# First attention of a decoder layer: the causal mask moves from a TensorE matmul to a VectorE add

## The chip, the cores and the metric

The kernel runs on one core of a Trainium2 chip. The time is device time in microseconds (us) of one execution. Five engines work in parallel and meet only at semaphores: TensorE (PE), VectorE (DVE), ScalarE (ACT), GpSimd (POOL) and SyncE (SP), which issues the DMAs. Each engine takes its own instructions in the order in which they are written, so an instruction that waits holds back everything behind it on its engine.

## The reference

Sixteen batches of 56 tokens with 256 features pass through one decoder layer: a causal self-attention with 16 heads of 128, a second causal attention over a latent context, and a mixture of experts, each with a residual sum and a layer norm. The change touches the first attention alone:

```
scores  = einsum('bhse,bhme->bhsm', q, k) * scale
scores  = where(causal, -1e9, scores)
pattern = softmax(scores, axis=-1)
out     = einsum('bhse,hde->bsd', einsum('bhsm,bhme->bhse', pattern, v), W_O)
```

## The kernel before

The first attention goes head by head: a **step** s (0 to 15) is one head for all 16 batches. Four steps make a **group**; group 0 is written out and also carries the preparation of the second attention, groups 1 to 3 are a loop. The 16 score blocks of 56x56 of a head lie in one PSUM bank, `b_s`: 8 slots of 64 columns, each with one batch in rows 0 to 55 and one in rows 64 to 119, so that one instruction on 120 partitions x 448 elements handles a whole head.

What each engine does in step s, in the order of its queue:

- **PE**: `qk(s)`, the projections of the head as four blocks of six matmuls: queries and keys of the first half of the batches (here c0Q and c0K), then of the second half (c1Q and c1K). They alternate between two banks `b_qk`, so c1Q waits for the copy of c0Q out of its bank (L422, `qk_evac`), and so on. Then `transposes(s-1)` of the probabilities of the head before (it waits for POOL's `pn_ready`), `scores(s)`, and `pv(s-1)`, the product with the values. `scores(s)` first writes the mask into the whole bank with one bf16 matmul of an identity (L998), and then accumulates 16 fp32 products onto it (L1008, recorded as 32 instructions). In the first step of a group (i=0) `values(g)` follows, eight blocks into two banks `b_vo` (block j=2 and each later one waits for the copy, L498, of the block two before), and then `project(g-1)`, the output projection of the group before. In the last group the parts of `project` follow the last step directly, after a wait for the split weights `w_lo[O_]`.
- **ACT**: the four copies `evac_qk` (L422), with casts of weights (L407) between them; `evac_pT(s-1)` (L427); in steps i=2 and i=3 one more cast of weights (V or O); then `exp(s)` (L432), which waits for `sub_done`; `evac_z_hi(s-1)` (L438); in i=0 the eight copies of values (L498); and then the next step.
- **DVE**: `center(s)`: the row maximum out of `b_s` (L684) and the difference of scores and maximum out of `b_s` into the SBUF tile `prob` (L688); `row_sums(s)` (L694, L696), which waits for the exponential; `evac_z_lo(s-1)` (L701). In group 0 the preparation comes behind: splits of weights in step 0 (L653), and `expand_keys` (L722) eight times in step 1 and four times in steps 2 and 3.
- **POOL**: the low halves of weights, `w_l` (L325), and `norm(s)` (L318), which makes `probn` from `prob` and waits for DVE's reciprocal. After group 0 it clears the tile `v2` (L350).

Of the kernel before, what the change touches and what calls it, by code (L numbers as in the profile page):

```python
# [5 lines left out]
ALU = mybir.AluOpType  # L6
ACT = mybir.ActivationFunctionType
AX_X = mybir.AxisListType.X
# [5 lines left out]
NB, S, D = 16, 56, 256  # L14
N = NB * S
P = 128
# [5 lines left out]
SLOT = 64  # L22
ROWS = SLOT + S
# [17 lines left out]
def build(nc, x, xT, weights, ctxT, wk, wv, w2, b1, b2, out):  # L41
    with ExitStack() as ctx:
        def sb(name, shape, dt=F32):
            return ctx.enter_context(nc.sbuf_tensor(name, shape, dt))

        def ps(name, shape):
            return ctx.enter_context(nc.psum_tensor(name, shape, F32))

        def sem(name):
            return ctx.enter_context(nc.semaphore(name))  # L50
# [9 lines left out]
        qT = sb("qT", [P, N])  # L60
        kT = sb("kT", [P, N])
        v = sb("v", [P, PAIRS, G * E])
        prob = sb("prob", [P, 8, SLOT])
        probn = sb("probn", [P, 8, SLOT])
        pT = sb("pT", [P, PAIRS, SLOT])
        mx = sb("mx", [P, 8])
# [6 lines left out]
        ident_b = sb("ident_b", [P, P], BF16)  # L73
        mask = sb("mask", [P, 8, SLOT], BF16)
        hmask = sb("hmask", [P, HG])
        still = sb("still", [P, 512], BF16)
# [62 lines left out]
        b_s = b_st[:, 0, :]  # L139
        b_t = b_st[:, 1, :]  # L140
        b_z = ps("b_z", [P, 2, 512])
# [9 lines left out]
        zeroed, consts, still_zero = sem("zeroed"), sem("consts"), sem("still_zero")  # L151
# [2 lines left out]
        w_hi = [sem(f"w_hi{m}") for m in range(4)]  # L154
        w_lo = [sem(f"w_lo{m}") for m in range(4)]
        qk_ready, qk_evac = sem("qk_ready"), sem("qk_evac")
        s_ready, max_done, sub_done = sem("s_ready"), sem("max_done"), sem("sub_done")
        exp_done, sum_done, recip_done, pn_ready = (
            sem("exp_done"), sem("sum_done"), sem("recip_done"), sem("pn_ready"))
        t_ready, pt_ready = sem("t_ready"), sem("pt_ready")  # L160
# [489 lines left out]
        def _(dve):  # L650
# [29 lines left out]
            def center(s, first=False):  # L680

                dve.wait_ge(s_ready, s + 1)
                scores = b_s[0:ROWS, :].rearrange("p (a m) -> p a m", m=SLOT)[:, :, 0:S]
                dve.tensor_reduce(mx[0:ROWS, :], scores, AX_X, ALU.max).then_inc(max_done, 1)  # L684
                dve.wait_ge(max_done, s + 1)
                if not first:
                    dve.wait_ge(pn_ready, s)
                dve.tensor_tensor(prob[0:ROWS, :, 0:S], scores,  # L688
                                  mx[0:ROWS, :].unsqueeze(2).broadcast_to([ROWS, 8, S]),
                                  ALU.subtract).then_inc(sub_done, 1)  # L690

            def row_sums(s):
# [33 lines left out]
            def group(g, first=False):  # L726
                for i in range(G):
                    s = g * G + i
                    begin = first and i == 0
                    center(s, begin)  # L730
                    row_sums(s)
                    if not begin:
                        evac_z_lo(s - 1, (i - 1) % G)
                    if begin:
                        for h in range(2, G):
                            for m in (Q_, K_):
                                split_lo(m, qk_cols(m, h), h + 1)
                        for n, (lo, hi, src, rows) in enumerate((
                                (ctx_hl, ctx_hl, ctx_raw, slice(XL, 2 * XL)),
                                (wk_l, wk_h, wk_raw, slice(0, P)), (wv_l, wv_h, wv_raw, slice(0, P)))):  # L740
                            dve.wait_ge(ctx_hi, n + 1)
                            dve.tensor_tensor(lo[rows], src[rows], hi[rows].bitcast(F32),
                                              ALU.subtract).then_inc(ctx_lo, 1)
                    if first:
                        if i == 1:
                            dve.wait_ge(consts, 14)
                        for n in ctx_uses(i):
                            expand_keys(n)
                    if i == 0 and not first:
                        add_o(g - 1)  # L750
# [196 lines left out]
        def _(pe):  # L947
# [46 lines left out]
            def scores(s, first=False):  # L994

                if not first:
                    pe.wait_ge(sub_done, s)
                pe.matmul(b_s.rearrange("p (a m) -> p a m", m=SLOT)[:, :, 0:S], ident_b[:], mask[:, :, 0:S],  # L998
                          start=True, stop=False, skip_group_check=True)

                for t, c, r in ((t, c, r) for t in range(4) for c in range(2) for r in range(2)):
                    b = 4 * t + 2 * r + c
                    if b == 0:
                        pe.wait_ge(qk_evac, s * 4 + 2)
                    if b == NB // 2:
                        pe.wait_ge(qk_evac, s * 4 + 4)
                    cols = slice(b * S, (b + 1) * S)
                    mm = pe.matmul(b_s[SLOT * r:SLOT * r + S, t * P + SLOT * c:t * P + SLOT * c + S],  # L1008
                                   qT[:, cols], kT[:, cols], start=False, stop=True, skip_group_check=True)
                mm.then_inc(s_ready, 1)  # L1010

            def pv(s, i, g, first=False):
# [56 lines left out]

            pe.wait_ge(still_zero, 1)  # L1070
            for _ in range(WARM_UP):
                pe.matmul(b_z[:, 0, :], still[:, 0:P], still[:], start=True, stop=True)

            def group(g, first=False):


                for i in range(G):
                    s = g * G + i
                    begin = first and i == 0
                    if first:  # L1080
                        qk(s, i, begin, between=lambda c: [latent_keys(n) for n in ctx_uses(i)[c:c + 1]])
                    else:
                        qk(s, i, begin)
                    if begin:
                        pe.wait_ge(consts, 7)
                        pe.wait_ge(zeroed, 2)
                    else:
                        transposes(s - 1)
                    scores(s, begin)
                    if i == 0:  # L1090
                        if not first:
                            pv(s - 1, G - 1, g - 1)
                        values(g)
                        if not first:
                            project(g - 1)
                    else:
                        pv(s - 1, i - 1, g, first and i == 1)
# [325 lines left out]
```

## Time and profile before

| what | value |
|---|---|
| time, median of 3 runs | 315.8 us (315.03 to 318.35) |
| time of the profiled execution | 315.39 us |
| its span, first to last instruction | 313.2 us |
| PE busy | 292.8 us, 93% of the span |
| DVE busy | 152.5 us, 49% |
| ACT busy | 155.3 us, 50% |
| POOL busy | 94.9 us, 30% |
| mean granted TensorE clock | 0.994 of full speed |

The sum in the prediction is made against the profiled execution's 315.39 us, of which 2.2 us lie outside its span. A busy share says how much of the span an engine had an instruction in work, and not whether the end of the program waits for that engine. The first attention takes the span from its start to about 218 us, the rest belongs to the second attention and the experts, where nothing is changed.

### The profile page before, as it was taken

What the parts mean: (1) busy time and instruction counts of PE and PEld (TensorE: products, weight loads), DVE (VectorE), ACT (ScalarE), POOL (GpSimd) and SP (SyncE); (2) the same over time, 40 slices, a digit from 0 to 9 for tenths busy, and PEclk for the clock granted to TensorE, in tenths of its full rate; (3) what the DMA queues carried; (4) which work ended last, traced back from release to release, by engine and by line L of the source; (5) the groups of instructions that cost most, each with busy time, mean ns of one, the idle gap of its engine ahead of it and who ended that gap; (6) DMA issues with size and microseconds to landing.
All of it is one profiled execution on the core that took longest, in us unless ns stands there. A gap on an engine that the chain in (4) does not pass through costs nothing.

```text
span 313.2 us, 8099 instructions
## 1 busy us (share of the span) xinstructions
PE 292.8 (93%) x3377; PEld 248.1 (79%) x3377; DVE 152.5 (49%) x306; ACT 155.3 (50%) x321; POOL 94.9 (30%) x118
## 2 busy tenths in 40 slices
PE   7999999799999999999999999999887687999993
PEld 3778988579988887998888898889865466787782
DVE  3660799900244340114444031444968998566565
ACT  3575776331257753046764205775554656634341
POOL 6010447700036620014641001662342345310111
PEclk9999999979999999999999999999999999999999
DMA  6991000340000150000033000002000000000011
GB/s 186 247 321 48 3 2 3 101 170 2 0 2 2 69 203 0 2 0 2 2 124 148 0 2 2 2 2 70 0 2 0 2 2 3 0 2 2 0 66 52
DMA packets 8927, 14.47 MB, mean 46 GB/s; under 512 B 3008, under 2 KB 6592, under 8 KB 8896
## 3 DMA queue, kind: packets, MB, share of 16 engines
q1 hardware_dynamic: 8896, 14.00, 13.5%
q8 instruction: 26, 0.43, 0.6%
q14 instruction: 5, 0.04, 0.0%
HBM read 13.08 MB, written 0.92 MB: 45 GB/s over the span
## 4 chain that ended last, share of the span: by engine, by line
PE 69%; DVE 16%; ACT 4%; issue 3%; POOL 3%; DMA 2%; SPq 1%; POOLq 0%; ACTq 0%; DVEq 0%
PE b_vo L953 28%; PE b_qk L953 20%; DVE k L722 4%; PE b_z L1023 4%; PE b_st L1008 4%; PE b_z L953 3%; PE b_st L953 2%; DMA xraw<-xT 2%; DVE mx L868 2%; DVE raw L875 2%; PE b_st L989 2%; DVE rs L857 1%; PE b_st L1219 1%; PE b_vo L1274 1%; POOL raw L382 1%
## 5 line engine op out<-in xcount | busy, mean ns | idle before, releaser
L325 POOL TENSOR_TENSOR w_l<-raw,w_h 128x256 fp32r<-128x256 f32 (+1 forms) x50 | 47.8, 964 | 92.8 <-ACT w_h L407 92.4
L953 PE MATMUL b_qk<-xt_h,w_h 128*128 128x448 f32 x128 | 48.4, 378 | 0.9 <-DVE xt_l L787 0.9
L953 PE MATMUL b_qk<-xt_h,w_l 128*128 128x448 f32 x128 | 46.9, 367 | 0.0
L953 PE MATMUL b_qk<-xt_l,w_h 128*128 128x448 f32 x128 | 46.9, 367 | 0.0
L684 DVE TENSOR_REDUCE mx<-b_st 120x8 f32<-120x448 f32 x16 | 9.9, 622 | 58.7 <-PE b_st L1008 58.7
L422 ACT COPY qT<-b_qk 128x448 f32<-128x448 f32 x32 | 17.2, 538 | 38.4 <-PE b_qk L953 37.5
L709 DVE TENSOR_TENSOR acc<-b_vo,acc 128x512 f32<-128x512 f32 (+1 forms) x16 | 10.0, 624 | 51.5 <-PE b_vo L953 51.5
L953 PE MATMUL b_vo<-w_h,z_h 128*128 128x256 f32 x112 | 31.6, 283 | 0.3 <-POOL w_l L325 0.3
L318 POOL TENSOR_TENSOR probn<-prob,rinv 120x448 f32<-120x448 f32 x16 | 15.2, 952 | 53.4 <-DVE rinv L696 53.4
L953 PE MATMUL b_vo<-w_l,z_h 128*128 128x256 f32 x112 | 31.3, 280 | 0.0
L953 PE MATMUL b_vo<-w_h,z_l 128*128 128x256 f32 x112 | 31.3, 280 | 0.0
L498 ACT COPY v<-b_vo 120x512 f32<-120x512 f32 x32 | 18.7, 588 | 20.8 <-PE b_vo L953 20.7
L953 PE MATMUL b_vo<-w_h,xt_h 128*120 128x512 f32 x64 | 26.4, 412 | 2.2 <-ACT v L498 2.2
L407 ACT CAST w_h<-raw 128x256 fp32r<-128x256 f32 (+1 forms) x58 | 27.7, 489 | 0.0
L953 PEld LDWEIGHTS b_qk<-xt_h,w_h 128*128 128x128 f32 x128 | 24.0, 188 | 4.5 <-issue 1.1
L953 PE MATMUL b_vo<-w_h,xt_l 128*120 128x512 f32 x64 | 26.0, 407 | 0.0
L953 PE MATMUL b_vo<-w_l,xt_h 128*120 128x512 f32 x64 | 25.9, 405 | 0.0
L953 PEld LDWEIGHTS b_qk<-xt_l,w_h 128*128 128x128 f32 x128 | 24.0, 188 | 2.2
L953 PEld LDWEIGHTS b_qk<-xt_h,w_l 128*128 128x128 f32 x128 | 24.0, 188 | 1.9
L432 ACT ACTIVATE prob<-prob 120x448 f32<-120x448 f32 x16 | 9.3, 579 | 30.1 <-DVE prob L688 30.1
L361 POOL TENSOR_TENSOR rstd<-veps,neg_half 128x2 f32<-128x2 f32 (+1 forms) x12 | 7.9, 660 | 47.4 <-DVE veps L770 47.3
L422 ACT COPY kT<-b_qk 128x448 f32<-128x448 f32 x32 | 17.1, 534 | 10.3 <-PE b_qk L953 10.1
(165 smaller groups left out, 638.9 us busy)
## 6 DMA issues: line engine op xcount, KB each, us to landing
raw<-weights SPq DMA_DIRECT2D x18, 512.0 KB, 4.0
xraw<-xT SPq DMA_DIRECT2D x2, 448.0 KB, 4.9
acc<-x SPq DMA_DIRECT2D x1, 896.0 KB, 6.0
raw<-weights SPq DMA_DIRECT2D x2, 384.0 KB, 8.0
out<-acc SPq DMA_DIRECT2D x3, 256.0 KB, 2.2
ctx_raw<-ctxT SPq DMA_DIRECT2D x2, 238.0 KB, 8.2
raw<-weights SPq DMA_DIRECT2D x2, 128.0 KB, 3.2
av<-wk SPq DMA_DIRECT2D x1, 128.0 KB, 6.3
```

The source lines that it names most:

```text
L318: pool.tensor_tensor(probn[0:ROWS, :, 0:S], prob[0:ROWS, :, 0:S], rinv[0:ROWS, :].unsqueeze(2).broadcast_to([ROWS, 8, S]), ALU.mult).then_ ...
L325: pool.tensor_tensor(cols(w_l), cols(raw), cols(w_h).bitcast(F32), ALU.subtract).then_inc(w_lo[m], 1)
L407: act.copy(cols(w_h), cols(raw)).then_inc(w_hi[m], 1)
L422: act.copy(dst[:, (n // 2) * HALF:(n // 2 + 1) * HALF], b_qk[n % 2][:, 0:HALF]).then_inc(qk_evac, 1)
L432: act.activation(prob[0:ROWS, :, 0:S], prob[0:ROWS, :, 0:S], ACT.Exp, scale=ATTN_SCALE).then_inc(exp_done, 1)
L498: act.copy(v[0:ROWS, j, :], b_vo[j % 2][0:ROWS, :]).then_inc(v_evac, 1)
L684: dve.tensor_reduce(mx[0:ROWS, :], scores, AX_X, ALU.max).then_inc(max_done, 1)
L709: dve.tensor_tensor(a, b_vo[j % 2][:, 0:len(t) * D].rearrange("p (t d) -> p t d", d=D), a, ALU.add).then_inc(o_added, 1)
L722: dve.tensor_scalar(k2[:, g, 8 * c:8 * c + 8, h, :], staged(n).rearrange("p (b m) -> p b m", m=S), hmask[:, h:h + 1], None, ALU.mult).then ...
L953: last = pe.matmul(out_, a, b, start=(start and n == 0), stop=(stop and n == len(steps) - 1), **kw)
L1008: mm = pe.matmul(b_s[SLOT * r:SLOT * r + S, t * P + SLOT * c:t * P + SLOT * c + S], qT[:, cols], kT[:, cols], start=False, stop=True, skip ...
L1023: mm = pe.matmul(b_z[SLOT * c:SLOT * (c + 1), r, pair * S:(pair + 1) * S], v[rows, pair, e:e + SLOT], pT[rows, pair, 0:S], start=True, sto ...
```

## The change

`scores(s)` no longer has the mask matmul, and its 16 products start their own accumulation (`start=True`). DVE adds the mask on the way out of the bank: a new `tensor_tensor` reads the scores in `b_s` and the bf16 tile `mask`, and writes the sum into `prob`. Maximum and difference then both read `prob` in SBUF, the difference in place. The wait of the next `scores` for the free bank moves from the difference (`sub_done`) to the add (`mask_done`); the wait for the probabilities of the step before (`pn_ready`) moves from the difference to the add. The ten warm-up matmuls on zeros write to `b_s` in place of `b_z`.

```diff
@@ DVE, center(s)
                 dve.wait_ge(s_ready, s + 1)
                 scores = b_s[0:ROWS, :].rearrange("p (a m) -> p a m", m=SLOT)[:, :, 0:S]
-                dve.tensor_reduce(mx[0:ROWS, :], scores, AX_X, ALU.max).then_inc(max_done, 1)
+                masked = prob[0:ROWS, :, 0:S]
+                if first:
+                    dve.wait_ge(consts, 7)
+                else:
+                    dve.wait_ge(pn_ready, s)
+                dve.tensor_tensor(masked, scores, mask[0:ROWS, :, 0:S], ALU.add).then_inc(mask_done, 1)
+                dve.wait_ge(mask_done, s + 1)
+                dve.tensor_reduce(mx[0:ROWS, :], masked, AX_X, ALU.max).then_inc(max_done, 1)
                 dve.wait_ge(max_done, s + 1)
-                if not first:
-                    dve.wait_ge(pn_ready, s)
-                dve.tensor_tensor(prob[0:ROWS, :, 0:S], scores,
-                                  mx[0:ROWS, :].unsqueeze(2).broadcast_to([ROWS, 8, S]),
+                dve.tensor_tensor(masked, masked, mx[0:ROWS, :].unsqueeze(2).broadcast_to([ROWS, 8, S]),
                                   ALU.subtract).then_inc(sub_done, 1)
@@ PE, scores(s)
                 if not first:
-                    pe.wait_ge(sub_done, s)
-                pe.matmul(b_s.rearrange("p (a m) -> p a m", m=SLOT)[:, :, 0:S], ident_b[:], mask[:, :, 0:S],
-                          start=True, stop=False, skip_group_check=True)
+                    pe.wait_ge(mask_done, s)
...
-                                   qT[:, cols], kT[:, cols], start=False, stop=True, skip_group_check=True)
+                                   qT[:, cols], kT[:, cols], start=True, stop=True)
@@ PE, warm-up
-                pe.matmul(b_z[:, 0, :], still[:, 0:P], still[:], start=True, stop=True)
+                pe.matmul(b_s, still[:, 0:P], still[:], start=True, stop=True)
```

## Rows read from the trace of the kernel before

**Rows 1.** The page, busy time of each engine, share of the span, instructions.
```profile
PE 292.8 (93%) x3377; PEld 248.1 (79%) x3377; DVE 152.5 (49%) x306; ACT 155.3 (50%) x321; POOL 94.9 (30%) x118
```

**Rows 2.** Timeline (start us, duration us, engine, line, operation, count) of PE, steps 5 and 6.
```profile
92.86 0.36 PE L953 MATMUL b_qk<-xt_h,w_h 128*128 128x448 f32 x1
...
95.75 0.35 PE L998 MATMUL b_st<-mask,ident_b 128*128 128x448 bf16 x1
96.03 1.04 PE L1008 MATMUL b_st<-kT,qT 128*56 128x56 f32 x32
```

**Rows 3.** Chain that ended last (start us, us, what), the mask matmul of step 6.
```profile
95.91 0.19 PE b_st L998
```

**Rows 4.** Timeline of DVE, step 5.
```profile
89.32 0.62 DVE L684 TENSOR_REDUCE mx<-b_st 120x8 f32<-120x448 f32 x1 [6.04 <-PE b_st L1008]
89.98 0.62 DVE L688 TENSOR_TENSOR prob<-b_st,mx 120x448 f32<-120x448 f32 x1
91.25 0.62 DVE L694 TENSOR_REDUCE rs<-prob 120x8 f32<-120x448 f32 x1 [0.65 <-ACT prob L432]
```

**Rows 5.** Timeline of ACT, from step 5 to step 6.
```profile
90.64 0.58 ACT L432 ACTIVATE prob<-prob 120x448 f32<-120x448 f32 x1 [1.93 <-DVE prob L688]
...
91.96 0.55 ACT L422 COPY qT<-b_qk 128x448 f32<-128x448 f32 x1
```

**Rows 6.** Timeline of PE in step 0, a matmul behind a wait and the next.
```profile
9.62 0.47 PE L971 MATMUL b_qk<-xt_h,w_h 128*128 128x448 f32 x1 [0.39 <-ACT qT L422]
9.93 0.36 PE L971 MATMUL b_qk<-xt_h,w_l 128*128 128x448 f32 x1
```

**Rows 7.** Timelines of DVE, ACT and PE, from step 1 to step 4.
```profile
32.36 0.62 DVE L684 TENSOR_REDUCE mx<-b_st 120x8 f32<-120x448 f32 x1 [9.20 <-PE b_st L1008]
...
59.49 0.61 DVE L684 TENSOR_REDUCE mx<-b_st 120x8 f32<-120x448 f32 x1
...
62.12 1.09 ACT L498 COPY v<-b_vo 120x512 f32<-120x512 f32 x2
...
62.77 0.49 PE L953 MATMUL b_vo<-w_h,xt_h 128*120 128x512 f32 x1 [2.22 <-ACT v L498]
```

**Rows 8.** Windows (us; busy of PE, PEld, DVE, ACT, POOL; PEclk; DMA share; GB/s).
```profile
64.00:65.00 1.00, 1.00 (x4) 0.78 (x3) 0.00 (x0) 0.07 (x1) 0.00 (x0) 0.50 1.04 348
```

**Rows 9.** Timelines of DVE, ACT and PE in step 0.
```profile
13.94 0.62 DVE L684 TENSOR_REDUCE mx<-b_st 120x8 f32<-120x448 f32 x1
...
15.73 0.57 ACT L498 COPY v<-b_vo 120x512 f32<-120x512 f32 x1
...
16.44 0.42 PE L953 MATMUL b_vo<-w_h,xt_h 128*120 128x512 f32 x1
```

**Rows 10.** Timelines of DVE and POOL: step 0, and POOL in step 6.
```profile
16.98 1.16 DVE L653 TENSOR_TENSOR w_l<-raw,w_h 128x256 fp32r<-128x256 f32 x1
...
16.87 0.99 POOL L318 TENSOR_TENSOR probn<-prob,rinv 120x448 f32<-120x448 f32 x1 [10.01 <-DVE rinv L696]
...
97.10 1.27 POOL L325 TENSOR_TENSOR w_l<-raw,w_h 128x512 fp32r<-128x512 f32 x1 [0.39 <-ACT w_h L407]
```

**Rows 11.** Timelines of ACT and PE, values of group 2 behind step 8.
```profile
115.32 0.59 ACT L498 COPY v<-b_vo 120x512 f32<-120x512 f32 x1
...
116.52 0.39 PE L953 MATMUL b_vo<-w_h,xt_h 128*120 128x512 f32 x1
```

**Rows 12.** Timelines of PE and POOL behind step 15.
```profile
210.40 0.38 PE L953 MATMUL b_vo<-w_h,z_h 128*128 128x256 f32 x1 [0.27 <-POOL w_l L325]
...
211.96 0.94 POOL L318 TENSOR_TENSOR probn<-prob,rinv 120x448 f32<-120x448 f32 x1 [1.61 <-DVE rinv L696]
...
213.32 0.58 PE L989 MATMUL b_st<-ident,probn 120*120 120x120 f32 x4
```

**Rows 13.** Timelines of DVE and POOL in step 3.
```profile
54.30 5.28 DVE L722 TENSOR_SCALAR k<-xraw,hmask 128x448 f32<-128x448 f32 x2
...
55.46 3.51 POOL L350 MEMSET v<- 128x4096 f32 x1
```

More of the change, by code:

```diff
@@ L156, in build @@
         qk_ready, qk_evac = sem("qk_ready"), sem("qk_evac")
-        s_ready, max_done, sub_done = sem("s_ready"), sem("max_done"), sem("sub_done")
+        s_ready, mask_done, max_done, sub_done = sem("s_ready"), sem("mask_done"), sem("max_done"), sem("sub_done")
         exp_done, sum_done, recip_done, pn_ready = (
```

## The prediction

> **What bounds the kernel now.** I read the busy shares first, then the chain of waits, then the timelines of the four engines over one step. TensorE is busy for 93% of the span and DVE for 49% [rows 1], and in groups 1 to 3 the chain runs from PE instruction to PE instruction: PE is the bound there. Taken alone this says that work moved from PE to DVE is a gain. The share doesn't say how late DVE may be, so I followed the softmax of step 5. Its scores are ready at 89.27 us; DVE takes maximum and difference with starts 0.66 apart [rows 4]; ACT, with nothing else to do, waits 1.93 for the difference and takes the exponential at 90.64, then the high half of z, and then at 91.96 the copy of c0Q of step 6, with no idle time before it: this copy has been waiting in the queue behind the exponential [rows 5]. It ends at 92.51. PE's c1Q needs its bank and starts at 92.86 [rows 2]. With 0.05 for the semaphore (the first of the two copies at 62.12, of 0.59 each, ended at 62.71 and let PE start at 62.77 [rows 7, 11]) the **slack is 0.30**. That is the number on which this change hangs. The other seven steps that are followed by a `qk` repeat it with 0.28 to 0.30.
>
> Elsewhere DVE is the bound already: from the maximum of step 1 at 32.36 to that of step 4 at 59.49 the chain stays on DVE (center, exponential, row sums, z, key expansion), and then goes over ACT to PE, which had been idle for 2.22 us at 62.77 [rows 7].
>
> **The price of each part.** Removed on PE: a mask matmul a step. From its start to that of the scores are 0.28 [rows 2]; the chain gives it 0.19 [rows 3], and its own record is 0.35 long [rows 2]. The scores take its place in the queue, so start to start is the nearest: 0.28, bounds 0.19 and 0.35. Added on DVE: an operation on 120x448 with one PSUM and one SBUF input, as the difference is now: 0.62, or 0.66 from start to start with the wait [rows 4]. The whole of it stands ahead of maximum, difference and exponential, so everything behind the exponential comes 0.66 later after the scores. Maximum and difference now read SBUF: the row sum, a reduction of the same shape out of SBUF, takes 0.62 like the maximum out of PSUM [rows 4], so nothing is given back.
>
> A page says otherwise. The Trainium skill's VectorE: DVE Perf Modes, section "The TRN2 errata", gives 58 fixed cycles to an operation from SBUF and 120 to one from PSUM; 62 cycles at its 0.96 GHz are an estimate of 65 ns, 0.13 on the two a step, and by that the sum below would be about 1.9 us lower. The row sum's 0.62 speaks against it.
>
> *Step 0.* The maximum starts at 13.94, behind DVE's own weight splits, so PE's earlier scores help nobody. The first copy of values runs from 15.73 to 16.30 and lets PE go on at 16.44 [rows 9]. With 0.66 it ends at 16.96, PE starts at 17.01: +0.57, and +0.10 because a matmul behind a wait is followed after 0.31 [rows 6] where 0.21 is usual. Together +0.67.
>
> *Steps 1 to 4.* Each of the four centers lies on DVE's chain: 4 x 0.66 = +2.64. PE's savings of steps 2, 3 and 4 buy nothing, since scores wait for DVE; that of step 1 counts.
>
> *Steps 5, 6, 7, 9, 10, 11, 13, 14.* The 0.66 uses up the slack of 0.30: c1Q waits 0.36, and 0.10 for the restart: 8 x 0.46 = +3.68. In this position the exponential sets PE's pace, and what is late next is c1K, c1Q's successor, and then everything behind it by the same amount.
>
> *Contention in steps 6, 7, 10, 11, 14.* POOL splits a 512 column weight half from 97.10 to 98.37 [rows 10]. The scores of step 6 end at 97.07, by the saving at 96.79; the new difference wants to run from 96.79 + 0.05 + 2 x 0.66 = 98.16. It reads two SBUF tiles. What that costs, rows 10 show: a DVE split of 128x256 with two SBUF inputs, otherwise 0.42, took 1.16 beside POOL's operation of 16.87 to 17.86, and was done at 18.14, 0.28 behind its end, which is the bare 256 elements. So the new difference would stream its 448 elements (0.47) from 98.37 and end at 98.84, against 98.78: 0.07, 5 x 0.07 = +0.35. Bounds: 0, and 0.21 each where it starts from nothing at 98.37, which is 1.05.
>
> The Trainium skill's SBUF — State Buffer, section "Who interferes with whom", has it that a Vector instruction with two SBUF inputs contends with a GpSimd instruction that reads SBUF, and one with a single SBUF input doesn't. By that rule the add and the maximum stay free and the difference alone pays. If it blocked for the full instruction the sum would be 0.7 higher.
>
> *Steps 8 and 12.* Behind them come the values. The first copy ends at 115.91, block j=2 starts at 116.52 [rows 11]; with 0.66 and the semaphore PE goes at 116.62: 0.10, and 0.10 for the restart: 2 x 0.20 = +0.40.
>
> *Step 15.* PE waits for POOL's weight half until 210.40 [rows 12], which hangs on c1K and not on the mask, so nothing is saved. The norm ends at 212.90, and the transposes start at 213.32 [rows 12]. It moves by 0.66 - 0.28 + 0.07 to 213.35, PE at 213.40: +0.08, with the restart +0.18.
>
> *Saved:* 0.28 in steps 1, 5 to 14, that is 11 x 0.28 = -3.08. `scores` waits between its halves for the second copy of keys, 96.06 in step 6; its second half would begin near 96.2, so this stays free. Moving the `pn_ready` wait ahead costs nothing: the norm before is long done. No DMA is moved. The warm-up's bank has no reader.
>
> **Sum:** 0.67 + 2.64 + 3.68 + 0.35 + 0.40 + 0.18 - 3.08 = +4.84, so 315.39 + 4.84 = 320.23. The shown median is 0.4 above that execution, so I say **320.4 us**. With the saving at 0.35, no restart cost (12 x 0.10) and no contention the sum is +2.5 (317.9); with 0.19, +5.83, and with the full contention +6.5 (321.9). PE's clock is one more term: after the idle 2.22 us it was granted full speed for a microsecond and then 0.50, the 1.2 GHz level [rows 8], for 3.3 us, in which eight matmuls came 0.43 instead of 0.23 apart: 1.5 us. The idle time grows to 3.5 us. I take the same loss; bounds none (-1.5) and double (+1.5).
>
> **The rivals.**
>
> *PE stays the bound (0.04).* For it speaks the 93%, and that ACT is half idle. It needs a slack of 0.66 or more at c1Q and hidden centers in group 0, and decides against me if the copy of c0Q isn't really what c1Q waits for. Against it the copy's start right behind the exponential. Time: 315.39 - 15 x 0.28 = 311.2.
>
> *The slack is larger than the records say (0.08).* Ends of matmuls are modelled. Then only steps 0 to 4, 8, 12 and 15 pay: 0.67 + 2.64 + 0.58 - 3.08 = +0.8, 316.2. It decides where the slack is 0.66 instead of 0.30.
>
> *The collision of step 3 is missed (0.04).* A key expansion asked for at 54.30 was held until POOL's clearing of `v2` ended at 58.97 [rows 13]. If DVE now got in ahead of POOL, center 4 would start with the scores, at 58.5, in place of 61.9: -3.4, and with the idle time goes the slow clock's 1.5: 315.4, no change. Against it: both queues are released by the same reciprocal of step 3, so they move together.
>
> *The slow clock lasts longer (0.08):* 320.4 + 1.5 = 321.9.
>
> *The add costs nothing visible (0.02),* being paid back by shorter SBUF operations: 316 or less. No two rows of one shape show such a difference.
>
> My forecast has 0.74, of which 0.14 lie below +1%. About 1% is what a measurement of this kernel tells from no change: 312.6 to 319.0. Slower 0.60 + 0.08 + 0.01 = 0.69, faster 0.04 and half of the last two small ones = 0.06, the rest, 0.25, within. The range runs from 317.4 to 322.6; it leaves out the cases near 316 and below.
>
> **What would show it.** In steps 5 to 14 the time from scores to scores grows from 7.80 to 7.98, PE shows a wait for ACT's copy of c0Q ahead of c1Q (about 0.4 each), and mask matmuls are gone. The new add takes 0.62 and the maximum out of SBUF 0.62. The maximum's row of step 4, the add in its place, starts near 61.9; PE's restart on the values of group 1 moves from 62.77 to about 65.8. The difference of steps 6 and 7 is longer than 0.62, that of step 5 is not. I am wrong if c1Q starts with no gap, or if DVE's operations out of SBUF are shorter than 0.6.

## The result, and the profile after

The changed kernel takes 320.63 us in the median of 4 runs (320.6 to 322.19), the kernel before, run beside it, 315.86 (315.03 to 318.35): 1.0196 times as long, with a 95% interval of 1.0149 to 1.0243. Run once more beside other runs of the kernel before (e11 below) it was 1.0185 (1.0133 to 1.0236). The profiled execution took 320.67 us with a span of 318.8, against 315.39 and 313.2. All ratios here are of fast runs: one run of e1, at 325.96 us, fell in a slower state of the chip and is left out of them.

First the page of the changed kernel: busy time of each engine, and from part 5 the groups that tell most (count, busy, mean ns; idle time before them and who ended it).

```profile
PE 292.7 (92%) x3361; PEld 246.1 (77%) x3361; DVE 162.9 (51%) x322; ACT 154.2 (48%) x321; POOL 94.1 (30%) x118
...
L957 PE MATMUL b_qk<-xt_h,w_h 128*128 128x448 f32 x128 | 49.4, 386 | 4.5 <-ACT qT L422 3.6
...
L689 DVE TENSOR_TENSOR prob<-b_st,mask 120x448 f32<-120x448 f32 x16 | 9.9, 621 | 54.8 <-PE b_st L1009 54.8
```

Against [rows 1] PE has 16 instructions fewer and its busy time hardly moved; DVE has 16 more, of 621 ns each. What is new stands in the idle column: the first matmul of a block of projections now waits for ACT's copy of the queries, 3.6 us in all. By the timeline 1.97 of these are three waits in steps 1, 2 and 3 (0.39, 0.52 and 1.06), where DVE is behind anyway, and 1.62 are the eight waits of groups 1 to 3 that the prediction is about.

Then the step that answers to [rows 2, 4, 5], step 5 to step 6 of the changed kernel; timelines of DVE, ACT and PE (start, duration, what).

```profile
92.15 0.62 DVE L689 TENSOR_TENSOR prob<-b_st,mask 120x448 f32<-120x448 f32 x1 [5.77 <-PE b_st L1009]
92.81 0.62 DVE L691 TENSOR_REDUCE mx<-prob 120x8 f32<-120x448 f32 x1
93.46 0.62 DVE L693 TENSOR_TENSOR prob<-prob,mx 120x448 f32<-120x448 f32 x1
...
94.12 0.58 ACT L432 ACTIVATE prob<-prob 120x448 f32<-120x448 f32 x1 [2.40 <-DVE prob L693]
95.44 0.55 ACT L422 COPY qT<-b_qk 128x448 f32<-128x448 f32 x1
...
95.42 0.36 PE L957 MATMUL b_qk<-xt_l,w_h 128*128 128x448 f32 x1
96.04 0.47 PE L957 MATMUL b_qk<-xt_h,w_h 128*128 128x448 f32 x1 [0.26 <-ACT qT L422]
96.34 0.36 PE L957 MATMUL b_qk<-xt_h,w_l 128*128 128x448 f32 x1
98.61 0.57 PE L993 MATMUL b_st<-ident,probn 120*120 120x120 f32 x4
```

ACT waits 2.40 for the difference, 0.47 more than in [rows 5]. The copy of c0Q ends at 95.99, and c1Q starts at 96.04, 0.62 behind the matmul ahead of it where 0.21 is usual: a gap of 0.41, of which the profile calls 0.26 idle, since it lets the matmul before run on. Behind it the next follows after 0.30. The scores of steps 5 to 8 start at 91.06, 99.11, 107.13 and 115.19; the periods are 8.05, 8.02 and 8.06, against 7.80, 7.74 and 7.79; the forecast was 7.98. The operations out of SBUF take the same 0.62 as before.

Group 0 and the restart of PE, which answer to [rows 7]:

```profile
32.38 0.62 DVE L689 TENSOR_TENSOR prob<-b_st,mask 120x448 f32<-120x448 f32 x1 [9.01 <-PE b_st L1009]
...
62.02 0.61 DVE L689 TENSOR_TENSOR prob<-b_st,mask 120x448 f32<-120x448 f32 x1
...
65.94 0.78 PE L957 MATMUL b_vo<-w_h,xt_h 128*120 128x512 f32 x1 [3.17 <-ACT v L498]
```

From the first to the second row it is 29.64 where it was 27.13, and PE comes back at 65.94 where it was 62.77.

### The profile page after: what moved, and what is told of

Same layout as the page of the kernel before. It is cut to its first block, busy times and chain, and to the rows that moved or that the text cites. A ratio compares the mean times of both kernels' runs of the same rounds, so it can differ in the third digit from the quotient of the medians.

```text
span 318.8 us, 8098 instructions
## 1 busy us (share of the span) xinstructions
PE 292.7 (92%) x3361; PEld 246.1 (77%) x3361; DVE 162.9 (51%) x322; ACT 154.2 (48%) x321; POOL 94.1 (30%) x118
## 4 chain that ended last, share of the span: by engine, by line
PE 57%; DVE 21%; issue 8%; ACT 6%; POOL 4%; DMA 1%; POOLq 0%; ACTq 0%; SPq 0%; DVEq 0%
PE b_vo L957 27%; PE b_qk L957 13%; DVE k L726 4%; PE b_z L957 3%; PE b_st L1009 3%; PE b_st L957 2%; DVE prob L693 2%; DVE mx L691 2%; DVE prob L689 2%; POOL w_l L325 2%; DVE mx L872 2%; DVE raw L879 2%; PE b_st L993 1%; ACT z_h L438 1%; DVE rs L861 1%
## 5 line engine op out<-in xcount | busy, mean ns | idle before, releaser
L325 POOL TENSOR_TENSOR w_l<-raw,w_h 128x256 fp32r<-128x256 f32 (+1 forms) x50 | 46.9, 953 | 90.8 <-ACT w_h L407 72.3
L957 PE MATMUL b_qk<-xt_h,w_h 128*128 128x448 f32 x128 | 49.4, 386 | 4.5 <-ACT qT L422 3.6
L689 DVE TENSOR_TENSOR prob<-b_st,mask 120x448 f32<-120x448 f32 x16 | 9.9, 621 | 54.8 <-PE b_st L1009 54.8
L957 PEld LDWEIGHTS b_vo<-w_h,z_h 128*128 128x128 f32 x112 | 21.1, 188 | 0.8 <-POOL w_l L325 0.6
```

What stands on the lines that cost most here:

```text
L325: pool.tensor_tensor(cols(w_l), cols(raw), cols(w_h).bitcast(F32), ALU.subtract).then_inc(w_lo[m], 1)
L689: dve.tensor_tensor(masked, scores, mask[0:ROWS, :, 0:S], ALU.add).then_inc(mask_done, 1)
L957: last = pe.matmul(out_, a, b, start=(start and n == 0), stop=(stop and n == len(steps) - 1), **kw)
```

## The experiments

Twelve kernels ran. "Of before" is always the ratio to the kernel before on the same chip, with its interval. The theory under test: the 0.66 that the add puts ahead of the exponential reaches PE by two ways, DVE's own chain in group 0 and the queue of ACT in groups 1 to 3, and little else of the change matters.

**e1, the delay without the saving.** The kernel before and a spare operation:

```diff
...
+                dve.tensor_tensor(spare[0:ROWS, :, 0:S], scores, mask[0:ROWS, :, 0:S], ALU.add).then_inc(spare_done, 1)
+                dve.wait_ge(spare_done, s + 1)
                 dve.tensor_reduce(mx[0:ROWS, :], scores, AX_X, ALU.max).then_inc(max_done, 1)
```

> The kernel before, mask matmul kept, with one more DVE operation of the add's shape (into a spare tile) ahead of the maximum: the delay of the change without its saving. Queue theory (the exponential, 0.66 later, holds the copy of c0Q back, and group 0 pays on DVE): the changed kernel's time plus the saving that it lacks, 11 x 0.19 = 2.1, so near 322.8 us, with a PE wait for ACT's copy ahead of c1Q in 8 steps of groups 1 to 3. Rival (the loss comes from what was rewritten: products that start their own accumulation, or maximum and difference out of SBUF): 315.9, no change.

Measured: 323.55 us in the median of three runs (321.08 to 324.85), 1.0316 of before (1.0264 to 1.0369). That is more than the 322.8 expected (1.022), and the scatter is wide. The trace is closer: the periods are 8.19 to 8.26, that is 7.80 + 0.45, and from the scores of step 5 to those of step 15 it is 123.92 us, 4.14 more than the kernel before and 2.07 more than the changed kernel, for 2.1 expected. Its span of 319.3 is 2.6 above that of e11, in which the clock stayed up as well. What the other runs of e1 add to this isn't shown. The timeline of PE in steps 6 and 7 shows the wait and the mask matmul side by side.

```profile
97.03 0.57 PE L995 MATMUL b_st<-ident,probn 120*120 120x120 f32 x4
97.44 0.35 PE L1004 MATMUL b_st<-mask,ident_b 128*128 128x448 bf16 x1
97.72 1.04 PE L1014 MATMUL b_st<-kT,qT 128*56 128x56 f32 x32
...
102.71 0.47 PE L959 MATMUL b_qk<-xt_h,w_h 128*128 128x448 f32 x1 [0.20 <-ACT qT L424]
```

The delay alone makes the loss, and the rival that the rewritten products or the reads from SBUF make it is ruled out.

**e2, the saving without the delay.** No mask at all in the first attention, on no engine:

```diff
-                pe.matmul(b_s.rearrange("p (a m) -> p a m", m=SLOT)[:, :, 0:S], ident_b[:], mask[:, :, 0:S],
-                          start=True, stop=False, skip_group_check=True)
...
-                                   qT[:, cols], kT[:, cols], start=False, stop=True, skip_group_check=True)
+                                   qT[:, cols], kT[:, cols], start=True, stop=True)
...
```

> The kernel before without any causal mask in the first attention (the mask matmul is left out, the products start their own accumulation, DVE reads the bank as before): the saving of the change without its price. If the saving is the 0.19 of the chain in the 11 steps in which PE sets the pace: 315.9 - 2.1 = 313.8 us. If it is the 0.28 from start to start: 312.8 us. Rival (starting the accumulation anew costs what the matmul gave): 315.9.

Measured: 313.16 us, 0.9933 of before (0.9907 to 0.996), 2.1 us less, as 11 times 0.19 would have it. The trace gives less: the periods are 7.61, but only where the kernel before has 7.80 is that 0.19; where it has 7.74 it is 0.13, and from step 8 to 9 it is 0.03, so that from the scores of step 5 to those of step 15 only 1.34 us are saved. The timeline says why it isn't 0.28.

```profile
102.37 0.57 PE L989 MATMUL b_st<-ident,probn 120*120 120x120 f32 x4
102.87 0.32 PE L1005 MATMUL b_st<-kT,qT 128*56 128x56 f32 x4
```

From transposes to scores it is 0.50. With the mask it was 0.41 to the mask matmul and 0.28 on to the scores (97.03, 97.44, 97.72 in e1's rows; the same in the kernel before). So the scores don't start in the mask's place: 0.09 of the way over is theirs, whoever stands ahead.

**e3, ACT's queue in another order**, in the changed kernel. In the steps of groups 1 to 3 that a `qk` follows (and in step 3), z's high half goes behind the first copy of the next step:

```diff
                     for n in range(4):
                         evac_qk(s, n)
+                        if n == 0 and (i > 1 or i == 0) and not first:
+                            evac_z_hi(s - 2, (i - 2) % G)
...
-                    if not begin:
+                    if not begin and i < (G - 1 if first else 1):
                         evac_z_hi(s - 1, (i - 1) % G)
...
+            evac_z_hi(NH - 2, G - 2)
```

> The changed kernel; on ACT the high half of z of the step before goes behind the first copy of the next step's queries (c0Q) instead of ahead of it, in the steps that a qk follows in groups 1 to 3. Queue theory: c0Q's copy starts 0.84 earlier, more than the 0.36 by which PE waited, so the wait of 0.35 and the restart of 0.10 go in 8 steps: 320.6 - 3.6 = 317.0 us, period 7.80 - 0.19 = 7.61 in these steps. Rival (the 0.66 reaches PE by the norm on POOL or by DVE's queue): 320.6, periods still 8.05.

Measured: 318.47 us, 1.0109 of before (1.0067 to 1.0151). The mechanism is hit and the total is not: 317.0 was expected. The periods are 7.58 to 7.60, and from the scores of step 5 to those of step 15 it is 118.26 us (91.67 to 209.93) where the changed kernel has 121.85: 3.59 less, for 3.6 expected. ACT and PE in step 5 and 6:

```profile
94.73 0.58 ACT L432 ACTIVATE prob<-prob 120x448 f32<-120x448 f32 x1 [2.39 <-DVE prob L696]
95.26 0.53 ACT L422 COPY qT<-b_qk 128x448 f32<-128x448 f32 x1
95.69 0.98 ACT L438 CAST z_h<-b_z 128x448 fp32r<-128x448 f32 x2
...
98.77 0.57 PE L996 MATMUL b_st<-ident,probn 120*120 120x120 f32 x4
99.27 1.04 PE L1012 MATMUL b_st<-kT,qT 128*56 128x56 f32 x32
```

The exponential is as late as ever (2.39 idle), and PE doesn't care, since the copy comes straight behind it. So it is the copy in the queue and not the exponential, the norm or DVE that held PE. Two things eat into the gain. One is in group 0: the first such deferral is in step 3, PE's wait at the values of group 1 grew from 3.17 to 4.28, DVE's last key expansion ended later, and the scores of step 5 start 0.61 later (91.67 against 91.06). The other is behind the first attention: in this trace the granted clock fell a second time, to 0.50 from 265 to 268.5 us, where it stayed at 1.00 in the changed kernel; at step 15 it is 2.98 ahead, by the spans only 1.7.

**e4, the same order in the kernel before**, as a control.

> The same reordering of ACT's queue in the kernel before, as a control. Queue theory: c1Q had a slack of 0.30 there, so nothing waits that could stop waiting: 315.9 us, no change within 1%, periods of 7.80. Rival (the order as such is faster by less work or less contention, whatever the mask does): 312 to 313 us, the same 3.6 as in the changed kernel.

Measured: 315.78 us, 1.0041 of before (1.0008 to 1.0075), periods of 7.82, 7.81 and 7.81. The order by itself gains nothing (if anything it costs 0.4%); it gains only where the add has used up the slack.

**e5 and e6, POOL's clearing of `v2` in step 0**, in the changed kernel and in the one before:

```diff
                         norm(s, i == 0)
+                        if i == 0:
+                            pool.memset(v2[:], 0.0).then_inc(v2_zeroed, 1)
+                            pool.wait_ge(v2_zeroed, 1)
...
             group(0, first=True)
-            pool.memset(v2[:], 0.0).then_inc(v2_zeroed, 1)
-            pool.wait_ge(v2_zeroed, 1)
```

> The changed kernel with POOL's clearing of v2 moved from behind group 0 to behind the norm of step 0, where POOL is idle for 18 us. If the key expansion of step 3 is held by it on the path: center 4 starts with the scores of step 4 (58.7 instead of 62.0), PE's idle time of 3.2 us at the values of group 1 nearly goes, and with it the stretch at the 1.2 GHz level (1.5 us): 320.6 - 3.3 - 1.5 = 315.8 us. If the clock falls all the same: 317.3. Rival (group 0 is held by something else, the expansion's own 1 us each): 320.6.

> The kernel before with the same move. PE's idle time there was 2.2 us and the slow clock 1.5 us: 3.7 less, 0.988 of the kernel before. With e5 it tells what the mask's change costs when DVE no longer bounds group 0: the four times 0.66 of steps 1 to 4 should shrink to the two or three waits at c1Q (0.4 to 0.6 each) that PE can see, so the changed kernel stays 3 to 4 us behind this one. Rival (the cost in group 0 doesn't hang on DVE's chain): the difference stays 4.8.

Measured: e5 316.03 us, 1.0057 of before (1.0028 to 1.0086); e6 310.72 us, 0.9889 (0.9843 to 0.9936). e5, timelines of DVE in steps 3 and 4:

```profile
54.47 4.06 DVE L727 TENSOR_SCALAR k<-xraw,hmask 128x448 f32<-128x448 f32 x4
58.45 0.61 DVE L690 TENSOR_TENSOR prob<-b_st,mask 120x448 f32<-120x448 f32 x1
```

The same four expansions in the kernel before, timeline of DVE:

```profile
52.53 7.05 DVE L722 TENSOR_SCALAR k<-xraw,hmask 128x448 f32<-128x448 f32 x4
```

They take 4.06 in place of 7.05, and center 4 starts with the scores. e6 has no wait of PE left at the values of group 1. The mechanism of group 0 holds: the expansion was held by the clearing, DVE's chain by the expansion, and PE by the chain. The size of what remains was wrong. I expected the changed kernel to come within 3 to 4 us of the other; it stays 5.3 behind (316.03 against 310.72), 5.1 by the spans (313.8 and 308.7). In steps 1 to 4 of e6 the profile shows no wait of PE, while in e5 c1Q waits in each of steps 1, 2 and 3 (0.47, 0.56 and 0.48): what DVE adds is then a loss in full. From the scores of step 1 to those of step 4 e5 needs 25.84 us and e6 24.10, so 0.58 a step, which is 0.66 and the restart of 0.10 less the 0.19 of the mask matmul.

**e7, both moves in the changed kernel.**

> The changed kernel with both moves: z's high half behind the copy of c0Q, and the clearing of v2 in step 0. From e3's 1.011 of the kernel before, less PE's idle time of 4.3 us and 1.5 us of slow clock: 0.993, near 312.8 us. If the two gains overlap, 1.00.

Measured: 312.97 us, 0.9984 of before (0.9959 to 1.0008), between the two figures expected: the change made even, no more. PE's wait at the values of group 1 is 1.28 here and 0.21 in e5, by the deferral in step 3.

**e8, the mask on DVE only in groups 1 to 3**, with both moves. Group 0 has the mask matmul and centers out of the bank; the loop has the add.

```diff
-                    center(s, begin)
+                    if first:
+                        center_bank(s, begin)
+                    else:
+                        center(s)
...
+                if on_pe:
+                    pe.matmul(b_s.rearrange("p (a m) -> p a m", m=SLOT)[:, :, 0:S], ident_b[:], mask[:, :, 0:S],
+                              start=True, stop=False, skip_group_check=True)
```

> As e7, but group 0 keeps the mask matmul and the centering out of the bank, and only groups 1 to 3 add the mask on DVE; in the first step of these groups z's high half goes behind the first copy of values. Then no added DVE operation lies where DVE or the queue of ACT sets PE's pace: e6's time less 0.19 in the ten steps 5 to 14, near 0.982 of the kernel before. If DVE's extra 0.66 still shows anywhere, e6's time or more, 0.988.

Measured: 310.28 us, 0.9877 of before (0.9829 to 0.9926). This beats both kernels; it can't be told from e6 by the times (310.72). The trace says that the change does give a little once it is nowhere in the way: from the scores of step 5 to those of step 15 it is 118.53 us against e6's 119.69, 1.16 less. It isn't the 1.9 expected, since step 8 to 9 and 12 to 13 give nothing (28.76 against 28.70 and 28.70), and where e6 has a period of 7.73 there are only 0.10 to gain. e2 shows the same there (28.76 against 28.79 in the kernel before); why, stays open.

**e9, a longer stream of instructions.** One thing in the trace had no reason: late in the second attention, where nothing was changed, the changed kernel loses 0.37 us. Timeline of DVE, changed kernel:

```profile
259.60 1.09 DVE L872 TENSOR_REDUCE mx<-b_z 120x16 f32<-120x896 f32 x1
261.17 1.09 DVE L879 TENSOR_TENSOR raw<-b_z,mx 120x896 f32<-120x896 f32 x1 [0.48 <-DVE mx L872]
```

In the kernel before this gap is 0.11. The edit, ahead of everything on DVE:

```diff
...
+            for i in range(8):
+                dve.memset(spare[:, i, 0:2], 0.0).then_inc(spare_done, 1)
+                dve.wait_ge(spare_done, i + 1)
```

> The kernel before with eight tiny DVE memsets and their waits (2 elements a partition, into a spare tile) at the very start, where DVE idles for the first weights: DVE's stream is 16 instructions longer ahead of the second attention, as in the changed kernel (17), and nothing else is changed. Open is why one difference late in the second attention is preceded by 0.48 us of idle DVE, in place of 0.11, in all kernels with the longer centering (the changed one, e1, e3, e5, e7) and in none of the others (before, e2, e4, e6, and e8 with 8 more). If the position in DVE's stream makes it: 0.48 appears here in the same place, and the span grows by 0.36 at most, 316.2 us. If the timing of the attention makes it: 0.11 as before, 315.9.

Measured: 1.0011 of before (0.9981 to 1.0041), and the gap is 0.11 (the two rows of e9):

```profile
253.11 1.09 DVE L873 TENSOR_REDUCE mx<-b_z 120x16 f32<-120x896 f32 x1
254.31 1.09 DVE L880 TENSOR_TENSOR raw<-b_z,mx 120x896 f32<-120x896 f32 x1
```

So 16 more instructions at the start don't make it. (e8 executes 12 more DVE operations than the kernel before, not 8 as the expectation has it.) That it is the timing isn't shown either: the gap is 0.48, in exactly this place, in the changed kernel, e1, e3, e5, e7, e10 and e11, whose times differ by 10 us, and 0.10 or 0.11 in the others. All the former have one more DVE operation in each of the 16 steps; e8 and e12, with one more in 12 of them, have 0.10. The cause stays open.

**e10, a delay shorter than the slack**, in the kernel before: e1's edit on one slot.

```diff
...
+                dve.tensor_tensor(spare[0:ROWS, 0, 0:S], scores[:, 0, :], mask[0:ROWS, 0, 0:S], ALU.add).then_inc(spare_done, 1)
+                dve.wait_ge(spare_done, s + 1)
```

> The kernel before with a short DVE operation (one slot of 56 elements into a spare tile) ahead of the maximum, some 0.25 us with its wait, less than the slack of 0.30 at c1Q. Slack theory: in groups 1 to 3 no wait ahead of c1Q, periods of 7.80 as before; only DVE's chain of steps 1 to 4 pays, 4 x 0.25, and step 0 some 0.2: 1.004 of the kernel before, 317.1 us. Rival (every delay of the exponential is passed on to PE, in proportion): periods of 8.0 and 318.9 us.

Measured: 317.01 us, 1.0062 of before (1.0029 to 1.0095). Timeline of PE, scores of steps 6 and 7:

```profile
97.51 1.04 PE L1014 MATMUL b_st<-kT,qT 128*56 128x56 f32 x32
...
105.35 0.36 PE L1014 MATMUL b_st<-kT,qT 128*56 128x56 f32 x5
```

The periods are 7.81, 7.84 and 7.85, with no wait ahead of c1Q shown. Over the ten steps from 5 to 15 it is 120.08 us against 119.78. A delay of 0.25 costs 0.30 us there, one of 0.66 costs 4.14 (e1), where a price in proportion to the delay would have made the first 1.6. So a delay is nearly free as long as it is under the slack of 0.30. The time alone wouldn't tell the two apart: the interval reaches the 1.0095 of the rival. The rest of e10's loss is put down to step 0, where PE waited 0.42, to group 0, and to the 0.37 of the gap above.

**e11, the changed kernel again.**

> The changed kernel once more, on the chip of these runs, as the mark for e9, e10 and e12: 1.0196 of the kernel before, with an interval that was 1.0149 to 1.0243; by the traces' sum 5.2 to 5.6 us, 1.017.

Measured: 320.17 us, 1.0185 of before (1.0133 to 1.0236). Its trace tells chance from cause in two places. Windows of 16 us (length; busy of PE, PEld, DVE, ACT, POOL; PEclk; DMA share; GB/s), first of the changed kernel, then of e11:

```profile
60.00:76.00 16.00, 12.83 (x49) 9.60 (x49) 5.78 (x9) 5.34 (x10) 3.97 (x4) 0.89 0.32 119
```

```profile
60.00:76.00 16.00, 12.82 (x65) 10.17 (x64) 5.08 (x9) 5.92 (x11) 3.27 (x4) 1.00 0.29 106
```

PE idled 3.17 and 3.18 us there, and the clock fell in the one and not in the other. And the key expansions of step 2, changed kernel and e11:

```profile
46.15 4.64 DVE L726 TENSOR_SCALAR k<-xraw,hmask 128x448 f32<-128x448 f32 x4
```

```profile
46.02 4.06 DVE L726 TENSOR_SCALAR k<-xraw,hmask 128x448 f32<-128x448 f32 x4
```

The kernel is the same, so the 0.58 more in the profiled run of the changed kernel are chance; POOL splits weights at that time in both. The kernel before takes 4.06 there, like e11.

**e12, group 0 as before**, the rest as changed (e8's edit without the two moves).

> The changed kernel with group 0 as before (mask matmul, centering out of the bank; groups 1 to 3 add the mask on DVE): undoes one part. If the price is the sum of DVE's chain in group 0 and the queue of ACT behind it: step 4 pays 0.66, steps 5 to 14 pay 8 x 0.26 (periods 8.05 and 8.06), the rest about 0.1: +2.8 us, 1.009 of the kernel before, about half of the changed kernel's loss. If group 0 costs nothing: 1.017 like the changed kernel. If it costs all: 1.000.

Measured: 318.07 us, 1.0115 of before (1.0041 to 1.019), periods of 7.99, 8.04 and 8.06. The interval is wide, and it takes in what was expected (1.009); it excludes 1.000, and only just holds the 1.0185 of the whole change. By the medians group 0 is about 40% of the loss, with a wide margin. Most of the rest is the queue of ACT: from the scores of step 5 to those of step 15 e12 and e11 both need 121.79 us, 2.01 more than e9.

## Why the prediction was right

The forecast was 320.4 us, for 320.63. The mechanism held: DVE's chain in group 0, and in groups 1 to 3 the copy of c0Q behind the exponential. That the number came so close is partly luck, since errors in three terms cancel, as the end of this list shows. e9 (whose attention is the kernel before's) and e11 are the pair to hold its steps against, since in both the clock stayed up. An input of step 0 landed 0.5 earlier in e11 (DVE's cast of it starts at 8.01 against 8.51), which is why the first difference is negative. Starts of the scores, us:

```
step       1      4      5      8      9      12     13     15     span
e9       31.38  55.47  86.98  110.31  139.10  162.44  191.22  206.76  312.0
e11      31.15  56.95  88.98  113.04  141.80  165.90  194.66  210.77  316.7
e11-e9   -0.23   1.48   2.00    2.73    2.70    3.46    3.44    4.01    4.7
```

- *Step 0,* +0.57 and a restart of 0.10. In the changed kernel the first and the third block of values are 3.47 apart (13.09 and 16.56), in the one before 2.90: as predicted. (In e9 it is 3.01, since a weight split of DVE took longer there.)
- *Steps 1 to 4,* 4 x 0.66 = 2.64. In e11 the adds of steps 1 and 4 start at 32.23 and 61.31, 1.95 further apart than the maxima of [rows 7], which is 3 x 0.65, and PE's restart is 2.60 later behind the add of step 1. As predicted, and so are the figures of the profiled run, the add of step 4 at 62.02 (61.9) and PE at 65.94 (65.8), though a chance 0.58 and an input that landed 0.4 earlier hide in these and cancel.
- *The eight steps at c1Q,* 8 x 0.46 = 3.68. Measured 0.45 each (e1's period), 3.59 in all (e3). With steps 8 and 12 the delay costs 4.14 from the scores of step 5 to those of step 15 (e1), for 3.68 + 0.40. The slack of 0.30, the wait and the restart are right.
- *The saving* is the term that was mis-sized. "The scores take its place in the queue, so start to start is the nearest: 0.28" failed: it is 0.19, the lower bound, so 2.1 us and not 3.08. e2 has 2.1 by the medians. In the ten steps from 5 to 15 the changed kernel is 2.07 ahead of e1, 0.21 a step; without the delay it is less, 1.34 (e2 against the kernel before).
- *Contention,* 0.35: it didn't come. The differences of steps 6 and 7 take 0.62 and 0.63. POOL's split of step 6 ends at 101.64 and the difference runs from 101.51 to 102.13; by the prediction's own way of reckoning it would end at 101.64 + 0.47 = 102.11 at the earliest, so a saving 0.09 smaller is enough to make this term nothing. That a Vector operation with two SBUF inputs is held by POOL is shown by [rows 10] alone. The Trainium skill (SBUF — State Buffer, "Who interferes with whom") has the rule; no run here shows the new difference held. What the prediction takes from it of operations with a single SBUF input, it says only of those outside the two-port modes, as the add and the maximum are; the key expansions of [rows 13] have one such input too, and were held.
- *Steps 8 and 12,* 2 x (0.20 - 0.28) = -0.16. Measured -0.03 each.
- *Step 15,* +0.18. From the project's first matmul to the transposes it is 3.02 (215.48 to 218.50), for 2.92: +0.10.
- *The clock.* I took the same loss on both sides. It is a matter of the run: in the profiled kernel before the clock fell after 2.22 us of idle PE, in e9 after 2.28 it didn't, nor in e11 after 3.18. (The idle time was forecast at 3.5; in the changed kernel it is 3.17.) From the scores of step 4 to those of step 5 the former needs 32.80, e9 31.51: 1.3 us, close to the 1.5 that I worked out.
- *Not foreseen:* the 0.37 in the second attention.

The sum was 4.84; medians moved by 4.8, the profiled executions by 5.28, and e11 is 4.7 above e9, or 5.2 without the earlier input. The errors partly cancel. With 1.0 of saving too much, 0.35 of contention too much and 0.37 missed the sum would have been 5.9. That the traces have some 0.7 less isn't traced to one place: about 0.2 of it lies before the scores of step 1, 0.2 from there to step 5, and 0.2 between steps 5 and 15.

The Trainium skill's VectorE: DVE Perf Modes ("The TRN2 errata") would have SBUF operations shorter by an estimated 65 ns. The maximum reads SBUF now and takes 0.62 as it did out of the bank.

## What to carry to other kernels

The busy share of the engine that is relieved says little about what the move costs: look in the queue of each engine behind the work that gets later for an instruction that the bottleneck waits for, and measure its slack. Here PE, 93% busy, gave back 0.19 a step and lost 0.45 in groups 1 to 3, because a copy that frees its bank stood behind the exponential; one place further up in the same queue PE no longer waits (e3). In group 0 the whole 0.66 is paid, and only with the mask left on PE there does the change give anything (e8 against e7). And when a matmul is taken out, take what the chain of waits gives it, not the distance to the next start, of which part belongs to the next one.

## What the hardware showed that was not expected

- In the profiled run of the changed kernel PE idled for 3.17 us at the values of group 1 and was granted 0.50, the 1.2 GHz level, for 3.4 us; in e11, the same kernel, it idled for 3.18 in the same place and the granted clock stayed at 1.00. From the scores of step 4 to those of step 5 that is 33.39 against 32.03 us, 1.4 us between runs of one kernel, over a quarter of the effect measured here. The length of the idle time doesn't tell: of ten profiled executions with that idle time the clock fell in those with 2.22, 2.44, 2.58, 2.78, 3.12, 3.17 and 4.28 us and stayed up in those with 2.28, 2.98 and 3.18.
- POOL's 3.5 us memset, which only writes, held a DVE `tensor_scalar` of 0.44 us for its whole length, and moving it to where POOL is idle is worth 1.1% of the kernel before (e6). The Trainium skill's SBUF — State Buffer ("Who interferes with whom") has it that a `tensor_scalar` can take both of Vector's port pairs and that the one that comes second then blocks whole; the trace agrees with the block, with 7.05 for the four expansions of step 3 where 4.06 is usual. It doesn't plainly agree on who comes second: the held expansion is recorded from 54.30, 1.2 before the memset (55.46), while POOL's split ahead of the memset was still running.
- The fp32 products of 56 columns started later behind the transposes than the bf16 matmul did: 0.50 against 0.41.
